# Feed-forward input prepared inside the last attention step, last attention output by halves, and a new order of the sigmoid stage

## The diff under test

In attention: the statistics of the first 12 token tiles also give a bias; ScalarE normalises these tiles in steps 14 and 15 (y_rows), TensorE transposes them in step 15 ("YT") and ScalarE stores them in memory shared with the FFN. The last step's SUM is issued ahead of the last four values tiles, adds the exponentials of key tiles 10 and 11 itself, and the last output is scaled and split by halves. The statistics of the last four token tiles start in the attention block.

```diff
+    if n == STEPS - 1:
+        out += [("YT", g, kt) for kt in range(DK)]
...
+ADDED = (KT - 2, KT - 3)
+Y_ROWS = {(14, 2): (0, 1), (15, 0): (2,)}
...
 # TensorE
+                elif kind == "YT":
+                    wait(pe, y_rows_done, b + 1)
+                    for t in range(QT):
+                        mm = pe.transpose(out[:, t * 128:(t + 1) * 128], y_row(b, t)[:, i * 128:(i + 1) * 128], ident[:, :])
                 elif kind == "SUM":
+                    n = k[1]
+                    parts = [acc] + [prob[(KT * n + kt) % NP] for kt in range(ADDED[n == STEPS - 1] + 1, KT)]
+                    if n == STEPS - 1:
+                        wait(pe, exp_done, KT * (n + 1))
+                        parts.reverse()
+                    for i, part in enumerate(parts):
+                        if part is acc:
+                            wait(pe, add_done, KT * (n + 1))
+                        for h in range(2):
+                            mm = pe.matmul(out[64 * h:64 * h + 64, :], ones[:, 0:64], part[:, h * 512:(h + 1) * 512], ...)
...
                     for k in phase_jobs(n, g):
                         job(k)
+                    if (n, g) == (STEPS - 1, GROUPS - 1):
+                        job(("SUM", n))
                     for i in range(GT):
                         values(n, GT * g + i)
...
 # ScalarE
+            def y_rows(b):
...
+                for t in range(QT):
+                    ins = nc.scalar.activation(y_row(b, t), rows[:, at, :], ACT.Identity, scale=ts.rstd[:, at:at + 1],
+                                               bias=ts.bias[:, at:at + 1])
+            def high_half(c):
+                s = slice(c * 256, c * 256 + 256)
+                nc.scalar.activation(oh[:, s], osum[:, s], ACT.Copy).then_inc(oh_done, 1)
...
                     if g == 0 and n:
                         high_out(n - 1)
+                    for b in Y_ROWS.get((n, g), ()):
+                        y_rows(b)
...
 # VectorE
+            def norm_halves():
+                dve.reciprocal(rinv[:, :], J[BANK[k]]).then_inc(job_done[BANK[k]], 1)
+                wait(dve, pv_done, KT * STEPS)
+                for c in range(2):
+                    dve.tensor_tensor(osum[:, s], O[:, s], rinv[:, s], ALU.mult).then_inc(norm_done, 1)
+                for c in range(2):
+                    wait(dve, oh_done, STEPS + c)
+                    dve.tensor_tensor(ol[:, s], osum[:, s], oh[:, s].bitcast(F32), ALU.subtract).then_inc(ol_done, 1)
...
+            for i in range(2):
+                wait_done(dve, ("WO", STEPS - 1, i))
+                for t in range(NT - QT + 2 * i, NT - QT + 2 * i + 2):
+                    dve.bn_stats(ts.stat[:, t, :], rows[:, t, :])
```

```diff
-        ACT_GATES, POOL_PRODUCTS = (1, 2, 4, 5), (0, 1, 2, 3, 4)
-        ROUND_UPS, POOL_UPS, DVE_UPS = (4, 5, 0, 1, 2, 3), (4, 5), (0, 1, 2, 3)
+        ACT_GATES, POOL_PRODUCTS = (2, 4, 5), (0, 1, 2, 3, 4)
+        ROUND_UPS, ACT_UPS, DVE_UPS = (0, 1, 4, 5, 2, 3), (4, 5), (0, 1, 2, 3)
+        UPS_BESIDE = {0: (1,), 1: (2,), 2: (3,), 3: (4, 5), 4: (), 5: ()}
...
             for k in gates:
                 evacuate(k)
+            nc.scalar.activation(tmp[:, 5:6], sc[:, Y_:Y_ + 1], ACT.Sigmoid)
             for k in ups[0:4]:
                 evacuate(k)
             act.wait_ge(sc_done, GATE + 1)
-            rounded(G[:, TOK:2 * TOK], rs[:, GATE:GATE + 1]).then_inc(gm_done, 1)
...
+            for o in ACT_UPS:
+                act.wait_ge(uq_done, ROUND_UPS.index(o) + 1)
+                integers(U[o]).then_inc(ui_done, 1)
             act.wait_ge(sc_done, GS + 1)
...
-            for n, o in enumerate(POOL_UPS):
-                pool.tensor_tensor(u, u, magic[:, 0:1].to_broadcast([128, TOK]), ALU.subtract).then_inc(ui_done, 1)
+            pool.wait_ge(o_done, 1)
             for n, o in enumerate(POOL_LAST):
...
-                link(dve.tensor_reduce(one_in, src, AX.X, ALU.max))
-                dve.tensor_copy(pmax[:, 0:1], one_in).then_inc(pmax_done, 1)
+                dve.tensor_reduce(pmax[:, 0:1], src, AX.X, ALU.max).then_inc(pmax_done, 1)
...
-                pe.wait_ge(oparts_done, i + 1)
+                pe.wait_ge(ohigh_done, i + 1)
                 for t in range(2):
-                    steps = [(a, c, it) for it in range(OT) for a, c in ((yh, wdh), (yl, wdh), (yh, wdl))]
+                    steps = [(yh, c, it) for it in range(OT) for c in (wdh, wdl)] + [(yl, wdh, it) for it in range(OT)]
                     for s, (a, c, it) in enumerate(steps):
+                        if a is yl and t == 0 and it == 0:
+                            pe.wait_ge(oparts_done, i + 1)
```

More of the change, by code:

```diff
@@ L79, in phase_jobs @@
             out += [("LN", b + 1, 2, 0), ("LN", b + 1, 2, 1)] if p == 2 else [("V", b + 1, 0, 3)]
+    if n == STEPS - 1:
+        out += [("YT", g, kt) for kt in range(DK)]
     weights = {(14, 1): [(0, 0), (0, 1)], (14, 2): [(0, 2), (0, 3), (1, 0), (1, 1)], (15, 0): [(1, 2), (1, 3), (2, 0)],
                (15, 1): [(2, 1)], (15, 2): [(2, 2), (2, 3)]}
-    return out + [("WT", i, j) for i, j in weights.get((n, g), [])]
+    return [("WT", i, j) for i, j in weights.get((n, g), [])] + out if n == STEPS - 1 else \
+        out + [("WT", i, j) for i, j in weights.get((n, g), [])]
 def phase_maxima(n, g):
@@ L137, in place @@
             ks = phase_jobs(n, g)
-            jobs(ks, ks[0] if g and ks else None)
+            jobs(ks, ks[0] if g and ks and (n, g) != (STEPS - 1, GROUPS - 1) else None)
         job(("SUM", n), 0)
@@ L212, in build_attention @@
         kh, kl = ([sb(f"k{i}{s}", [128, NK], F32R) for s in range(2)] for i in "hl")
-        vals = [sb(f"vals{s}", [128, KT, 256]) for s in range(2)]
+        vals = [t.rearrange("p (k n) -> p k n", k=KT) for t in (early[:, 0:KT * 256], sb("vals1", [128, KT * 256])[:, :])]
         prob = [sb(f"prob{s}", [128, 1024])[:, :] for s in range(NP - 2)] + [xs[:, (NT + 4 * s) * D:(NT + 4 * s + 4) * D] for s in range(2)]
@@ L218, in build_attention @@
         cos_s, sin_s = cs[:, 0:NC], cs[:, NC:2 * NC]
-        kraw, rot, kcos = ([sb(f"{n}{i}", [128, NQ])[:, :] for i in range(2)] for n in ("kraw", "rot", "kcos"))
+        kraw = [early[:, KT * 256 + i * NQ:][:, 0:NQ] for i in range(2)]
+        rot, kcos = ([sb(f"{n}{i}", [128, NQ])[:, :] for i in range(2)] for n in ("rot", "kcos"))
         lnf = [fb[:, :], sb("lnf", [128, NQ])[:, :]]
@@ L389, in job @@
                     wait(pe, w_done, 4)
-                    wait(pe, ol_done, n + 1)
+                    wait(pe, ol_done, n + 1 + (i if n == STEPS - 1 else 0))
                     p = n % PAIRS
@@ L402, in job @@
                         mm = pe.transpose(out[:, t * 128:(t + 1) * 128], fw_raw[i][:, col:col + 128], ident[:, :])
-                elif kind == "SUM":
[L404 to L409, removed]
+                elif kind == "YT":
+                    _, b, i = k
+                    wait(pe, y_rows_done, b + 1)
+                    for t in range(QT):
+                        mm = pe.transpose(out[:, t * 128:(t + 1) * 128], y_row(b, t)[:, i * 128:(i + 1) * 128], ident[:, :])
+                elif kind == "SUM":
+                    n = k[1]
[7 more added lines that the diff above has]
+                        for h in range(2):
+                            mm = pe.matmul(out[64 * h:64 * h + 64, :], ones[:, 0:64], part[:, h * 512:(h + 1) * 512],
+                                           start=i == 0, stop=i == len(parts) - 1)
                 mm.then_inc(job_ready, 1)
@@ L514, in job @@
                                          ACT.Copy).then_inc(job_done[BANK[k]], 1)
+                elif kind == "YT":
+                    _, b, i = k
+                    wait(act, pv_done, KT * (STEPS - 2))
+                    if (b, i) == (2, 1):
+                        wait(act, rot_done[0], 64 * STEPS)
+                    nc.scalar.activation(early[:, i * TOK + b * NQ:][:, 0:NQ], src, ACT.Copy).then_inc(job_done[BANK[k]], 1)
                 elif kind == "WT":
@@ L537, in high_out @@
                 nc.scalar.activation(oh[:, :], osum[:, :], ACT.Copy).then_inc(oh_done, 1)
+            def high_half(c):
+                s = slice(c * 256, c * 256 + 256)
+                wait(act, norm_done, STEPS + c)
+                wait_ready(act, ("WO", STEPS - 2, 1))
+                nc.scalar.activation(oh[:, s], osum[:, s], ACT.Copy).then_inc(oh_done, 1)
+            def y_rows(b):
+                wait(act, rstd_done, 1)
+                for i in range(2):
+                    wait(act, k_lo[i], STEPS)
+                if b == 2:
+                    for i in range(DK):
+                        wait_ready(act, ("YT", 0, i))
+                for t in range(QT):
+                    at = QT * b + t
+                    ins = nc.scalar.activation(y_row(b, t), rows[:, at, :], ACT.Identity, scale=ts.rstd[:, at:at + 1],
+                                               bias=ts.bias[:, at:at + 1])
+                ins.then_inc(y_rows_done, 1)
```

(73 more changed lines are left out.)

65 lines of the change are left out of this document (36 added, 29 removed).

## The program it belongs to

```python
x = x + xattn(ctx_1024, layernorm(x), ...)   # softmax(q k^T) v, then @ Wo
x = x + ffn(layernorm(x), w_gate, w_up, w_down)

def act_qdq(x):                      # one scale for the whole tensor
    scale = jnp.maximum(jnp.max(jnp.abs(x)) / 32767.0, 1e-12)
    return jnp.clip(jnp.round(x / scale), -32768.0, 32767.0) * scale
def ffn(x, w_gate, w_up, w_down):    # 2048 tokens, 256 -> 768 -> 256
    x = act_qdq(x)
    up = act_qdq(x @ lpbq_dequant(w_up).T)
    gate = act_qdq(x @ lpbq_dequant(w_gate).T)
    sig = fixed_qdq_u16(jax.nn.sigmoid(gate))
    gate = act_qdq(gate * sig)
    o = act_qdq(gate * up)
    return o @ lpbq_dequant(w_down).T
```

## The kernel as it stood

| what | us |
|---|---|
| median of 3 runs (977.72 to 980.05) | 979.21 |
| the profiled execution's own time | 978.11 |
| its span in the trace | 975.9 |
| last values matmul of step 15 ends | about 764.8 |
| FFN block begins | 780.5 |
| scale of the FFN's input ready | 793.5 |
| up products done with tile 0, sigmoid stage begins on ScalarE | 839.8 |
| largest gate product found | 893.7 |
| its scale ready | 899.8 |
| largest gate times up found | 930.0 |
| first output product begins | 937.6 |
| last one ends | 972.6 |

### Its profile

How to read it: one execution, slowest core, us unless ns; L and a number is a source line. 1 busy time by engine, 2 the same in 40 slices (tenths; PEclk the granted TensorE clock), 3 DMA queues, 4 the chain that set the end, 5 groups by cost and what they waited for, 6 DMA issues and landing times. The chain is left out here.

```text
span 975.9 us, 12972 instructions
## 1 busy us (share of the span) xinstructions
PE 820.5 (84%) x4756; PEld 532.2 (55%) x4756; DVE 708.2 (73%) x891; ACT 482.6 (49%) x680; POOL 610.6 (63%) x373
## 2 busy tenths in 40 slices
PE   2679989999999979999998899999788669862088
PEld 1456555556655645655655566555544358641078
DVE  4564866985866697667758877888895285599965
ACT  5334455654454645544464635444343244797450
POOL 3538885877778776867886677789596400165400
PEclk9779989999999999999999999999999779995579
DMA  7110000001000000020000003000010000000001
GB/s 261 27 50 12 22 1 23 9 14 54 12 12 12 22 1 22 7 60 12 12 11 12 11 12 87 1 23 11 11 33 2 0 1 1 0 1 0 0 22 65
DMA packets 19388, 23.17 MB, mean 24 GB/s; under 512 B 3584, under 2 KB 13952, under 8 KB 19328
## 3 DMA queue, kind: packets, MB, share of 16 engines
q1 hardware_dynamic: 19328, 22.36, 8.0%
HBM read 11.87 MB, written 2.10 MB: 14 GB/s over the span
## 5 line engine op out<-in xcount | busy, mean ns | idle before, releaser
L664 DVE TENSOR_REDUCE mx<-ring 128x2 f32<-128x1024 f32 x192 | 229.3, 1222 | 124.0 <-PE ring L421 123.4
L823 POOL TENSOR_TENSOR acc<-acc,prob 128x1024 f32<-128x1024 f32 x96 | 230.5, 2401 | 20.5 <-ACT prob L526 8.3
L526 ACT ACTIVATE prob<-ring 128x1024 f32<-128x1024 f32 x128 | 127.8, 1026 | 132.0 <-PE ring L442 131.9
L454 PE MATMUL O<-prob,vals 128*64 128x512 f32 x512 | 119.6, 598 | 0.0
L823 POOL TENSOR_TENSOR acc<-acc,xs 128x1024 f32<-128x1024 f32 x48 | 114.9, 2394 | 7.5 <-POOL acc L823 2.7
L442 PE MATMUL ring<-qh,kh 64*128 64x512 f32 x384 | 92.7, 478 | 12.4 <-DVE mx L664 8.8
L421 PE MATMUL ring<-kh,qh 64*128 64x512 f32 x384 | 80.0, 438 | 23.2 <-DVE kh L656 17.7
L808 POOL TENSOR_TENSOR kcos<-kcos,rot 128x512 f32<-128x512 f32 x32 | 42.9, 1341 | 67.9 <-DVE kh L656 67.9
L442 PEld LDWEIGHTS ring<-qh,kh 64*128 64x128 f32 x384 | 37.2, 190 | 82.1 <-issue 39.0
L805 POOL TENSOR_TENSOR rot<-rot,cs 128x512 f32<-128x512 f32 x32 | 42.8, 1337 | 58.8 <-DMA rot<-kraw 58.8
L442 PE MATMUL ring<-qh,kl 64*128 64x512 f32 x384 | 78.5, 404 | 0.0
(11 more groups left out here) (231 smaller groups left out, 1970.5 us busy)
## 6 DMA issues: line engine op xcount, KB each, us to landing
rot<-kraw SPq DMA_DIRECT2D x128, 64.0 KB, 2.0
toks<-in_ctx SPq DMA_DIRECT2D x8, 512.0 KB, 4.6
out<-xs SPq DMA_DIRECT2D x8, 256.0 KB, 2.1
xs<-in_x SPq DMA_DIRECT2D x1, 1536.0 KB, 14.1
vals<-in_L_xattn_Wkv SPq DMA_DIRECT2D x2, 512.0 KB, 7.6
toks<-in_L_ffn_w_gate SPq DMA_DIRECT2D x1, 768.0 KB, 4.8
toks<-in_L_ffn_w_up SPq DMA_DIRECT2D x1, 768.0 KB, 6.4
cs<-in_L_ffn_w_down SPq DMA_DIRECT2D x1, 768.0 KB, 5.8
```

Source lines behind the costliest of these rows:

```text
L454: mm = pe.matmul(O[64 * h:64 * h + 64, :], vals[p // 2][:, kt, p % 2 * 128 + 64 * h:][:, 0:64], prob[t % NP][:, h * 512:(h + 1) * 512], st ...
L526: nc.scalar.activation(prob[t % NP], ring[TURN["T", n, kt] % 3][:, :], ACT.Exp).then_inc(exp_done, 1)
L664: dve.tensor_reduce(mx[:, :, qt, c], M[:, :].rearrange("p (h k) -> p h k", h=2), AX.X, ALU.max).then_inc(max_done, 1)
L823: pool.tensor_tensor(acc[:, :], acc[:, :], prob[t % NP], ALU.add).then_inc(add_done, 2 if kt == KT - 2 else 1)
```

## Timing with the edit

New time over old: 0.9833, so faster.

The changed kernel takes 962.5 us (960.44 to 964.55, 4 runs) against 978.89 us (977.72 to 980.05, 4 runs) for the kernel before: ratio 0.9833, 95% interval 0.9805 to 0.986, so 1.7% faster. Its profiled execution took 961.17 us, with a span of 959.4 us; the spans of the two traces differ by 16.5 us.

The account below looks back on a forecast made before the run. From attention's last step on, the kernel was taken as a chain of short stages, so most time removed is gained: 2.5 + 5 + 7 + 0.6 = 15 us, less about 1, giving 965 us, range 960 to 971.

Parts of the forecast that it names:

- Attention's end: Last attention step through WO: shorter tail and hidden reciprocal, less added work; a gain of 2 to 3 us, not 6.
- both prices: Attention's end: a third sum part (about 1.8 us) and 24 more step-15 transposes of 0.14 us or more delay the values.
- The FFN's input: Before the FFN: 12 of 16 normalising operations and 24 of 32 transposes go; with the statistics about 5 us gained.
- Fewer matmuls ahead of the gate products, 1 us lost: FFN start: TensorE does less before the gate products and may start them at the lower clock; about 1 us lost.
- The sigmoid stage and its scales, 7 us: Sigmoid stage, where ScalarE is the chain: shorter chain, shorter scale wait and products not overlapping; together 7 us gained.
- (a): Sigmoid stage: table load and one rounding leave ScalarE, VectorE limits the last tiles; 3 us gained at the largest gate product.
- (b): Scale behind the largest gate product: its wait on up tiles (3.22 us where 1.2 is normal) shortens; 2 us more.
- (c): Next stretch: ScalarE some 4 us late with two more up tiles, but VectorE's products no longer overlap GpSimd's; 2 us.
- The output: Output products: high parts first about 0.2 us and shorter scales 0.4, together 0.6 us gained.
- taking the high parts first: Output products: warming matmuls last until 937.46 and TensorE would have begun at 937.64 anyway; about 0.2 us gained.
- The shorter scales: Priced with the output: shorter scale operations gain 0.4 us.
- The way to a slower kernel: Step 15's jobs block score buffers and exponentials 5 us more each group, gate products start at half clock; about 985 us, slower 0.03.

## Afterwards

### Why the prediction was right, and what it mis-sized

**The whole.** 965 us was forecast, within 960 to 971; 962.5 us was measured, 16.4 us under the kernel before. The largest single cause is that the last attention step's sum of exponentials is issued ahead of the last values matmuls. In the kernel before, this move and the one GpSimd addition fewer that came with it took the time from 978.24 to 972.61 us, and 6.1 us from the stretch that ends with the scale of the FFN's input. With only the position put back in the changed kernel, that stretch grew by 4.2 us and the time by 3.9 us (966.44). The dropped addition by itself was not run. The rest is 2.8 us more in that stretch (1.7 for the last output by halves and the clock that it keeps up, 1.0 for the token rows prepared early) and 7.5 us behind it, in the sigmoid stage, the scales and the output: with those put back the kernel took 968.43 us, 5.9 over the changed kernel by the medians and 7.4 by the traces behind the scale. That the sum came so near is partly luck: attention's end gave 2.4 us more than forecast, the output 0.3 more, and 1 us of loss did not come, while the FFN's input gave 1.0 and the sigmoid stage 0.8 less.

**Attention's end: the term that was mis-sized.** A gain of 2 to 3 us was forecast; it was 4.9. The forecast had the mechanism, a 3.36 us reciprocal hidden beside the values matmuls, and both prices, a longer sum and more work in step 15 for the early rows (token rows that are normalised and transposed in steps 14 and 15 already). But both prices were too high. It moved the values' end from 764.8 to 773.6, 8.8 us, about what three parts of the sum at 1.8 us and 24 transposes at 0.14 us add up to (the forecast does not show its working); they ended at 771.2. The price of the sum's matmuls is that of the trace before, where TensorE had them right after an idle time of 2.62 us. Issued nearly without a gap, 12 of them took 3.15 us from first to last, less than the 3.57 us of the 8 before. With the early sum but without halves and early rows the values ended 4.5 us later than before, its wait for GpSimd included, and not 5.4; the early rows added 2.0 us and not 3.4. Four normalising operations take 2.0 us on ScalarE and not 1.3, since each takes 0.59 us, but little of that reached the values' end. From the values' end to that of WO (the product with the output weights) the forecast allowed 3.4 us and 3.25 were measured, so the miss lies in the values' end alone.

**The FFN's input.** 5 us was forecast, 3.95 measured. Leaving out 12 of 16 normalising operations and 24 of 32 transposes is worth 3.06 us of it; the other 0.9 is the 32 transposes at the higher clock. With these rows not prepared in attention the kernel took 965.46 us with a wide scatter (959.52 to 967.04), and by the traces this part nets 1.0 us: 3.06 gained less 2.04 paid in step 15. The forecast priced the transposes at 6.18 us, their time in a trace where TensorE came from WO at the lower clock. Coming from a WO at 2.4 GHz the same 32 took 5.30 us.

**Fewer matmuls ahead of the gate products, 1 us lost.** This did not happen: that stretch shrank from 42.33 to 41.95 us. The 9 warming matmuls, whose result is not used, ran slowly (3.91 us for 2.30 before), but the gate products then wait for VectorE's rounding anyway.

**The sigmoid stage and its scales, 7 us.** 6.2 us were measured up to the output's scale. (a) 3 us were forecast at the largest gate product, and 1.5 came: it is found 57.88 us behind the gates' scale before and 56.37 after. The table load of 1.28 us and one rounding left ScalarE's chain as forecast, 3.3 us. But two up tiles were moved beside one sigmoid, ahead of their products, so ScalarE waited 1.76 us for TensorE and 1.85 us for a gate tile. With them taken one by one the largest gate product came 54.47 us behind the gates' scale, so the forecast's 3 us were there, and it was these waits that took half of them, not VectorE's work. The total stayed even so (962.68 us), since the gain was given back later. (b) 2 us were forecast for the scale behind it and 2.2 came: VectorE's 3.22 us operation fell to 1.23 us; with up tiles 4 and 5 made integers by GpSimd again it took 3.23. (c) ScalarE, which now has those two tiles, paid for (b) in the next stretch exactly as much: from the up products' scale to the output's the kernel takes 42.96 us with the tiles on ScalarE and 42.94 with them on GpSimd. The gain between those two scales is GpSimd's wait for VectorE's four products: before, one VectorE operation of 2.29 us took 6.49 beside GpSimd's products; with the wait the stretch from the scale of gate times sigmoid to the output's is 4.5 us shorter when GpSimd also has the up tiles, 2.48 us in the changed kernel. The forecast of 2 us net for (c) holds. The Trainium skill, page "GPSIMD Engine Reference", section "Specifications", says that GpSimd's interfaces to on-chip memory are shared with VectorE, with contention when VectorE runs in a two-port mode or has two inputs there. The trace agrees: 6.49 for 2.29 us on two inputs, 3.22 for 1.23 us on one, while the maxima, one input and 2.2 to 2.3 us for the same tile also when alone, were not held up beside GpSimd's products.

**The output.** 0.2 us was forecast for taking the high parts first, 0.95 measured, and most of that is chance. TensorE now starts when its 12 warming matmuls are through, and those took 4.86 us in this execution. In the five kernels with the high parts first the stretch from the output's scale to the end takes 41.62 us where they took 4.52, and 42.81 where they took 5.49; in the three with the old order it takes 42.85 to 42.97. At equal warming time the gain is thus the forecast's 0.2 or less. The shorter scales, forecast at 0.4, gain about 0.3 us each (from the last maximum to the output's scale 2.90 us before and 2.60 after, to the gates' 2.36 and 2.05); they stand in the other stretches.

**The way to a slower kernel,** score buffers and exponentials blocked by 5 us in each group and gate products at half clock, was not seen: step 15 grew by 2 us in all.

### What to carry to other kernels

At the end of a pipelined stage, where nothing is left to overlap with, order TensorE's last jobs so that the one with the longest tail on other engines goes first; the matmuls left over hide the tail, and here they kept TensorE's clock up for what follows. A matmul's duration taken from a row right behind an idle time can be a half-clock price: look at the idle time in the brackets before using it for work that will be issued without a gap. Work moved from one stage into a stage that is itself full nets only the difference (here 3.1 less 2.0 us). Where GpSimd and VectorE both pass over large tiles, running them one after the other can be faster than side by side (here by about 4 us). And before a change is priced by medians that scatter by several us, compare the same stretch in both traces.

### What the runs showed of the hardware that was not expected

- GpSimd and VectorE took turns by whole instructions. In the kernel before, GpSimd's product starts at 909.96 and its second one at 914.5; VectorE's 2.29 us operation starts at 910.25 and ends at 916.74, some 2.2 us behind the first product, and GpSimd's second product then takes 6.56 us where 4.5 is usual. It goes both ways: GpSimd's first operation of making an up tile integers, started in the middle of a two-input operation of VectorE of 2.29 us, took 4.84 us in the kernel before, and its second one 3.60. Each engine's record includes the time it stood.
- A TensorE wait of 2.4 us in step 15 left the clock up in three traces of the same code there (score matmuls at 0.40 us) and brought it down in two (0.63 us), which cost 1.2 us. In these two the clock had also risen later behind the wait before it, which cost 1.3 us ahead of the split. Such a step between traces of equal code is as large as the whole worth of the early rows.
- Twelve equal warming matmuls took 4.52, 4.86, 5.08, 5.15, 5.23 and 5.49 us in traces of different kernels, the clock rising at different points of them.
